# A vision tower's expert layer: gate weights repeated by DMA through memory, one norm factor derived on GpSimd, and a new order of steps

### What is the reference?

```python
def _layernorm(x, axis=-1, eps=1e-05):
    m = jnp.mean(x, axis=axis, keepdims=True)
    v = jnp.var(x, axis=axis, keepdims=True)
    return (x - m) / jnp.sqrt(v + eps)

h = _L0_tok_ref(x, ...)                        # patches times W, plus b
h = h + _L0_attn_ref(_layernorm(h), ...)       # 8 heads, one key of 64 values
h = h + _L0_ffn_ref(_layernorm(h), ...)        # 8 experts, the best 2 of each token
h = h + _L1_attn_ref(_layernorm(h), ...)       # norms its input once more: h = layernorm(x, ln1_g, ln1_b)
h = h + _L1_ffn_ref(_layernorm(h), ...)        # a router picks tokens

def _L0_ffn_ref(x, Wg, bg, W1, b1, W2, b2):
    gate_scores = jnp.einsum('bsd,ed->bse', x, Wg) + bg
    topk_scores, topk_idx = jax.lax.top_k(gate_scores, 2)
    topk_probs = jax.nn.softmax(topk_scores, axis=-1)
    combine = jnp.sum(topk_probs[..., None] * jax.nn.one_hot(topk_idx, 8, dtype=x.dtype), axis=-2)
    out = jnp.zeros_like(x)
    for e in range(8):
        h = jax.nn.relu(jnp.einsum('bsd,hd->bsh', x, W1[e]) + b1[e])
        y = jnp.einsum('bsh,dh->bsd', h, W2[e]) + b2[e]
        out = out + combine[..., e:e + 1] * y
    return out
```

### Which lines change?

The 0/1 matrix, its four products and the four copies are gone. ScalarE stores the 8 rows of turned gate weights, a DMA writes them to memory, and two DMAs read them back, each repeating every second row on 64 partitions (0.8 MB for a pair), into g_sb, a tile pair that the first stage used. VectorE no longer splits the weights into a high and a low part. The statistics of norm "4" are gone: GpSimd computes its factor from the variance and factor of norm "3" (v3 r3 r3 + eps, to the power -0.5), and VectorE applies it with one multiplication in place of four scalings. The lists of steps of all engines are put in another order.

```diff
@@ -43,8 +43,8 @@
 POOL_NORMS = "m3"
-LN = {"a": 3, "m": 4, "3": 3, "4": 3, "5": 3, "6": 3}
-POW = {n: 3 if n in POOL_NORMS else 2 for n in LN}
+LN = {"a": 3, "m": 4, "3": 3, "4": 1, "5": 3, "6": 3}
+POW = {"a": 2, "m": 3, "3": 3, "4": 4, "5": 2, "6": 2}
 DEPTH1 = 5
 WO_AFTER = 3
 FF1_BANK = (1, 7)
...
@@ -206,11 +205,9 @@
         gmax = sb("gmax", [CH, G])
         gexp = sb("gexp", [CH, G, EXPERTS])
         gsum = sb("gsum", [CH, G])
-        comb = sb("comb", [CH, G, EXPERTS])
         comb2 = sb("comb2", [CH, G, 2 * C])
-        comb_t = sb("comb_t", [128, PAIR], F32R)
-
-        comb_b = prob[0][:, :].rearrange("p (q t) -> p q t", q=EP)
+        comb_t = sb("comb_t", [EXPERTS, PAIR])
+
         prod = prob[1][:, :].rearrange("p (q t) -> p q t", q=EP)
         x_m, x_l1, x_l2, x_l3 = (x_parts[:, k * PAIR:(k + 1) * PAIR] for k in range(4))
         turned = prob_t[0][0:CH, 0:3 * G * 2 * C].rearrange("p (k g d c) -> p k g d c", k=3, g=G, d=2)
...
@@ -258,7 +255,7 @@
              "pv_ready pv_kept back_ready ctx_norm ctx_wr0 ctx_wr1 ctx_ld00 ctx_ld01 ctx_ld10 ctx_ld11 wo_ready wo_sum wo_turned wo_added recip_done")
         sems("sp_waits pe_waits dve_waits")
-        sems("xm_t xm_hi xm_split gate_ready gate_link gate_exp comb_ready comb_stored cb_ready cb_stored ff1_ready "
+        sems("xm_t xm_hi xm_split gate_ready gate_link gate_exp comb_ready comb_stored comb_kept comb_ld0 comb_ld1 ff1_ready "
              "relu_done ff2_ready prod_done prod_sum moe_ready moe_added")
         sems("l1_xt l1_hi l1_split l1_k l1_kb l1_klink l1_kexp l1_kt l1_kts l1_q l1_qlink l1_qexp "
...
@@ -444,18 +442,45 @@
             run_lagged(sp, NP, DEPTH1, body1)
-            for j in range(0, NP):
+            def write_comb(j):
+                wait_apart(sp, S["sp_waits"], S["comb_stored"], j + 1)
+                sp.dma_start(comb_dram[j], comb_t[:, :]).then_inc(S["comb_kept"], 16)
+
+            def spread_comb(j):
+
+                sp.wait_ge(S["comb_kept"], 16 * (j + 1))
+                if j < 2:
+                    sp.wait_ge(S["scores_ready"], 16 * NP)
+                else:
+                    sp.wait_ge(S["prod_done"], EP * (j - 1))
+                for r in range(2):
+                    src = comb_dram[j].rearrange("(q r) t -> r q t", r=2)[r].partition_broadcast(C)
+                    sp.dma_start(g_sb[j % 2][r * C:(r + 1) * C, :, :], src).then_inc(comb_ld[j % 2], 16)
+
+            def store_out(j):
                 sp.wait_ge(S["l3_fin"], j + 1)
                 for c in range(2):
                     dst = out.rearrange("(j m) (c p) d -> j c p m d", m=2, c=2)[j, c]
                     sp.dma_start(dst, o_sb[:, 2 * c:2 * c + 2, :]).then_inc(S["l3_stored"], 16)
+
+            def body2(i, live):
+
+                def at(lag, step, *args):
+                    if live(lag):
+                        step(i - lag, *args)
+
+                at(2, spread_comb)
+                at(6, store_out)
+                at(1, write_comb)
+
+            run_lagged(sp, NP, DEPTH, body2)
             sp.wait_ge(S["l3_stored"], 32 * NP)
         @block.gpsimd
         def _(pool):
             k = 0
-            for t, v in ((ident, 0.0), (ident2, 0.0), (tie_tok, TIE), (tie_exp, TIE), (half, -0.5), (eps, EPS), (pick, 0.0)):
+            for t, v in ((ident, 0.0), (ident2, 0.0), (tie_tok, TIE), (tie_exp, TIE), (half, -0.5), (eps, EPS)):
                 nc.gpsimd.memset(t[:], v).then_inc(S["consts_ready"], 1)
                 k += 1
             pool.wait_ge(S["consts_ready"], k)
...
@@ -480,6 +502,21 @@
                 nc.gpsimd.tensor_tensor(ve[n][:, :], mv[n][:, :, 1], eps[:, :], ALU.add).then_inc(S[f"pow_{n}"], 1)
                 pool.wait_ge(S[f"pow_{n}"], POW[n] * j + 1)
                 nc.gpsimd.tensor_tensor(rstd[n][:, :], ve[n][:, :], half[:, :], ALU.pow).then_inc(S[f"pow_{n}"], 1)
+
+            def rstd_twice(j):
+
+                rstd_pow(j, "3")
+                tt = nc.gpsimd.tensor_tensor
+                pool.wait_ge(S["pow_3"], POW["3"] * j + 2)
+                at_least(pool, S["ln_4"], LN["4"] * j)
+                at_least(pool, S["pow_4"], POW["4"] * j)
+                tt(ve["4"][:, :], mv["3"][:, :, 1], rstd["3"][:, :], ALU.mult).then_inc(S["pow_4"], 1)
+                pool.wait_ge(S["pow_4"], POW["4"] * j + 1)
+                tt(ve["4"][:, :], ve["4"][:, :], rstd["3"][:, :], ALU.mult).then_inc(S["pow_4"], 1)
+                pool.wait_ge(S["pow_4"], POW["4"] * j + 2)
+                tt(ve["4"][:, :], ve["4"][:, :], eps[:, :], ALU.add).then_inc(S["pow_4"], 1)
+                pool.wait_ge(S["pow_4"], POW["4"] * j + 3)
+                tt(rstd["4"][:, :], ve["4"][:, :], half[:, :], ALU.pow).then_inc(S["pow_4"], 1)
             def norm_apply(j, n):
...
@@ -511,7 +548,7 @@
                 at_least(pool, S["l3_stored"], 32 * j)
                 nc.gpsimd.tensor_tensor(o_sb[:, :, :], o_t[:, :, :], base3[:, :, :], ALU.add).then_inc(S["l3_fin"], 1)
-            pool.wait_ge(S["consts_ready"], 14)
+            pool.wait_ge(S["consts_ready"], 11)
             def spread_x(j, k):
...
@@ -911,14 +947,6 @@
                     last = nc.tensor.transpose(bank[4][:, g_cols(g)], comb2[:, g, :], ident[0:CH, 0:CH])
                 last.then_inc(S["comb_ready"], 1)
-            def spread_gate(j, ep):
-
-                if ep == 0:
-                    pe.wait_ge(S["comb_stored"], j + 1)
-                else:
-                    pe.wait_ge(S["cb_stored"], EP * j + ep)
-                mm(bank[4][:, 0:PAIR], pick_r[:, ep, :], comb_t[:, :]).then_inc(S["cb_ready"], 1)
-
             def ff1(j, u):
                 for q in (2 * u, 2 * u + 1):
...
@@ -1083,48 +1116,39 @@
                 at(2, ff1, 7)
                 at(5, turn_l3)
                 at(4, l2_in, 0)
+                at(3, l1_kt)
                 at(2, ff2, 2)
                 at(2, ff2, 3)
-                at(3, l1_kt)
+                at(3, l1_g)
                 at(1, gate_mm)
                 at(5, l3_w)
-                at(4, l2_in, 1)
                 at(1, ff1, 0)
                 if i == 1:
                     setup_wx()
+                at(4, l2_in, 1)
+                at(3, l1_qm)
                 at(2, moe_out)
-                at(3, l1_g)
                 at(5, l3_wi)
+                at(1, ff1, 1)
                 at(4, l2_out)
-                at(1, ff1, 1)
-                at(3, l1_qm)
                 at(1, ff1, 2)
+                at(3, l1_mt)
+                at(5, l3_in, 0)
                 at(1, turn_gate)
                 if i == 1:
                     setup_qkv()
-                at(5, l3_in, 0)
-                at(3, l1_mt)
                 at(1, ff1, 3)
                 if i == 1:
                     setup_u()
                     body1(NP + DEPTH1 - 1, lambda lag: lag == DEPTH1)
-                at(1, spread_gate, 0)
+                at(3, l1_attn)
+                at(1, ff2, 0)
+                at(1, ff1, 4)
                 if i == 1:
                     first_of("u")
-                at(3, l1_attn)
-                at(1, ff1, 4)
-                at(1, spread_gate, 1)
-                at(1, ff2, 0)
-                at(1, ff2, 1)
-                at(1, spread_gate, 2)
+                at(5, l3_in, 1)
                 at(2, turn_l1)
                 at(1, ff1, 5)
-                at(5, l3_in, 1)
-                at(3, turn_l2)
-                at(2, l1_k)
-                at(1, spread_gate, 3)
-                at(1, ff1, 6)
-                at(2, l1_q)
             pe.wait_ge(S["exp_done"], 16 * NP)
             run_lagged(pe, NP, DEPTH, body2, 0, 2)
...
@@ -1244,13 +1268,8 @@
             def store_comb(j):
                 act.wait_ge(S["comb_ready"], j + 1)
-                at_least(act, S["cb_ready"], EP * j)
-                nc.scalar.activation(comb_t[:, :], bank[4][:, 0:PAIR], ACT.Copy).then_inc(S["comb_stored"], 1)
-
-            def store_gate(j, ep):
-                act.wait_ge(S["cb_ready"], EP * j + ep + 1)
-                at_least(act, S["prod_done"], EP * (j - 1) + ep + 1)
-                nc.scalar.activation(comb_b[:, ep, :], bank[4][:, 0:PAIR], ACT.Copy).then_inc(S["cb_stored"], 1)
+                at_least(act, S["comb_kept"], 16 * j)
+                nc.scalar.activation(comb_t[:, :], bank[4][0:EXPERTS, 0:PAIR], ACT.Copy).then_inc(S["comb_stored"], 1)
             def k_bias_add(j):
                 act.wait_ge(S["l1_k"], j + 1)
...
@@ -1310,23 +1329,26 @@
                     if live(lag):
                         step(i - lag, *args)
-                at(3, hi_l2)
-                at(1, store_gate, 3)
+                at(1, relu, 10)
+                at(1, relu, 11)
+                at(5, l3_gelu, 1)
+                at(2, k_bias_add)
                 at(1, relu, 12)
                 at(1, relu, 13)
+                at(3, hi_l2)
                 at(2, k_exp)
                 at(1, relu, 14)
+                at(4, hi_l3)
+                at(1, relu, 15)
                 at(2, q_exp)
```

(96 more changed lines are left out.)

### Where does the old version spend its time?

How to read it: one execution, slowest core, us unless ns; L and a number is a source line. 1 busy time by engine, 2 the same in 40 slices (tenths; PEclk the granted TensorE clock), 3 DMA queues, 4 the chain that set the end, 5 groups by cost and what they waited for, 6 DMA issues and landing times.

```text
span 1839.1 us, 42512 instructions
## 1 busy us (share of the span) xinstructions
PE 1728.6 (94%) x13900; PEld 1263.7 (69%) x13900; DVE 1442.8 (78%) x4940; ACT 1307.1 (71%) x3834; POOL 965.3 (52%) x978
## 2 busy tenths in 40 slices
PE   4999899899999999999989999999999999999976
PEld 3666667667667667667655777777777777777755
DVE  4667777777777777777756899999999999999973
ACT  0677577576776776776746788888888888888852
POOL 4555254444544544544215566666666666666642
PEclk8999999999999999999989999999999999999975
DMA  8574545556556546546220000000000000000000
GB/s 118 85 127 100 101 100 110 102 99 122 110 100 122 112 98 123 110 99 124 72 55 1 1 6 6 4 6 6 6 6 4 6 6 6 6 4 6 6 6 7
DMA packets 138857, 105.16 MB, mean 57 GB/s; under 512 B 45264, under 2 KB 125968, under 8 KB 138640
## 3 DMA queue, kind: packets, MB, share of 16 engines
q1 hardware_dynamic: 132656, 100.57, 28.4%
q10 hardware_dynamic: 5984, 1.89, 0.8%
HBM read 70.31 MB, written 32.11 MB: 56 GB/s over the span
## 4 chain that ended last, share of the span: by engine, by line
PE 60%; DVE 24%; ACT 7%; issue 6%; SPq 1%; DMA 1%; POOL 1%; DVEq 0%; ACTq 0%; POOLq 0%
PE bank L623 42%; PE bank L747 11%; DVE st L1477 4%; PE bank L769 3%; DVE prob_t L1493 3%; DVE prob_t L1711 2%; DVE mv L1481 2%; PE bank L699 2%; ACT L1264 2%; ACT hid L1242 2%; DVE n L1493 2%; DVE ctx_sb L1360 2%; DVE prob L1621 1%; DVE x_parts L1360 1%; DVE m_bd L1703 1%
## 5 line engine op out<-in xcount | busy, mean ns | idle before, releaser
L1157 ACT ACTIVATE prob<-bank,nmax 98x196 f32<-98x196 f32 x1024 | 421.4, 434 | 62.5 <-DVE nmax L1508 60.8
L526 POOL COPY hid<-x_sb 48x1568 f32<-48x1568 f32 x128 | 392.8, 3068 | 99.3 <-DVE y_a L1493 80.9
L1508 DVE TENSOR_REDUCE nmax<-bank 98x2 f32<-98x392 f32 x512 | 264.5, 558 | 99.8 <-PE bank L623 99.8
L1242 ACT ACTIVATE hid<-bank,b_c 128x392 f32<-128x392 f32 x512 | 274.4, 583 | 72.9 <-PE bank L623 70.2
L747 PEld LDWEIGHTS bank<-ident,prob 98*98 98x98 f32 x2048 | 179.2, 128 | 80.3 <-issue 46.0
L747 PE MATMUL bank<-ident,prob 98*98 98x98 f32 x2048 | 223.2, 252 | 10.6 <-DVE prob_t L1519 10.3
L623 PE MATMUL bank<-x_a,g_sb 64*98 64x196 f32 x2048 | 217.4, 341 | 6.0 <-ACT prob L1157 2.4
L1157 ACT ACTIVATION_READ_ACCUMULATOR prob<-bank,nmax 98x1 f32 x1024 | 222.2, 217 | 0.0
L623 PEld LDWEIGHTS bank<-x_a,g_sb 64*98 64x98 f32 x2048 | 159.9, 163 | 69.7 <-issue 55.1
L1168 ACT ACTIVATE prob_t<-bank 98x392 f32<-98x392 f32 x256 | 128.9, 503 | 103.5 <-PE bank L747 103.5
L480 POOL TENSOR_TENSOR ve_a<-mv_a,eps 98x4 f32<-98x4 f32 x32 | 6.4, 199 | 362.0 <-DVE mv_a L1481 362.0
(11 more groups left out here) (242 smaller groups left out, 3785.8 us busy)
## 6 DMA issues: line engine op xcount, KB each, us to landing
x_sb<-in_x_dram SPq DMA_DIRECT2D x189, 196.0 KB, 5.9
ctx_scratch<-ctx_sb SPq DMA_DIRECT2D x128, 196.0 KB
ctx_r<-ctx_scratch SPq DMA_DIRECT2D x64, 392.0 KB, 4.4
v_scratch<-v_lin SPq DMA_DIRECT2D x32, 98.0 KB, 2.1
v_tok<-v_scratch SPq DMA_DIRECT2D x64, 49.0 KB
out_dram<-ctx_sb SPq DMA_DIRECT2D x64, 49.0 KB
x_sb<-in_x_dram ACTq DMA_DIRECT2D x3, 196.0 KB, 7.4
ctx_r<-in_L_ffn_W_dram SPq DMA_DIRECT2D x2, 192.0 KB
```

What stands on the lines that cost most here:

```text
L526: nc.gpsimd.tensor_copy(dst, src[:, :, :, HALF_PX * half:HALF_PX * (half + 1)])\
L1157: last = nc.scalar.activation(prob[c][0:CH, n * TOK:(n + 1) * TOK], bank[b][0:CH, i * TOK:(i + 1) * TOK], ACT.Exp, bias=nmax[c][:, n:n + 1 ...
L1242: nc.scalar.activation(hid[:, ep % 2, q % 4, :], bank[FF1_BANK[q % 2]][:, 0:PAIR], ACT.Relu, bias=b1_c[:, q:q + 1]).then_inc(S["relu_done" ...
L1508: V.tensor_reduce(nmax[c][:, n:n + 3:2], bank[slot_banks("q", j, s // 2)[k % 2]][0:CH, 0:PAIR].rearrange("p (n t) -> p n t", n=2), AX_X, A ...
```

### What were the times without the change?

| | before |
|---|---|
| time, median of 3 runs | 1842.06 us (1841.2 to 1843.24) |
| profiled execution | 1840.83 us, span 1839.1 us |
| granted TensorE clock, mean | 0.97 |
| TensorE busy | 1728.6 us (94%) |
| VectorE busy | 1442.8 us (78%) |
| ScalarE busy | 1307.1 us (71%) |
| GpSimd busy | 965.3 us (52%) |

### Faster or slower?

Run time went down by 3.4%.

The changed kernel takes 1779.26 us, median of 4 runs (1778.66 to 1782.59), against 1842.63 us for the kernel before on the same chip. The ratio is 0.9661, 95% interval 0.9644 to 0.9678: 63 us faster. The forecast was 1801 us in a range of 1778 to 1832.

A forecast was written before the change was run, and what follows sets the result against it. The prediction took VectorE to bound the second stage, with TensorE also nearly full. VectorE losing 1.7 us and TensorE 1.5 a pair cut the period to about 24.4 us, 1.3 times 32 or 42 us: 1801 us, range 1778 to 1832.

The forecast's parts named there:

- the sum: Second stage, per pair: VectorE loses about 1.7 us, TensorE 1.5; period falls 1.3 us, times 32 pairs 42 us.
- The way through memory: Gate weights written and read back: some 6 us for 0.8 MB, about ten us between making and use, little waiting.
- A little is lost to the chain of waits and the new order: Second stage: a small loss from waits and reordered steps, which the prediction said it could not price.
- its 1 us of idle time a pair: TensorE's own order in the second stage: hardly 1 us idle per period.
- the 1.7 us: VectorE's predicted loss of work for each pair, from norm statistics, gate-weight operations and scalings: about 1.7 us.
- The two small operations on the gate weights: VectorE, each pair: two small operations removed, with their gaps about 0.4 us.
- Four scalings made one: VectorE, fourth norm: four scalings of 0.34 us become one operation estimated at 0.75 us, 0.3 us less.
- The strongest way to the other side: First weighing, heading VectorE's order, waits for broadcast or TensorE: 2.0 us a pair, 1865 us; chance of slower 0.11.

### Why was the prediction right, and where its sum was too small?

The direction and the range were right (1779.3 us in 1778 to 1832, at the very edge), the size was not: 42 us forecast, 63 measured. That the time fell inside the range is in part luck, since at least half of the gain came from the new order of steps, which the sum had counted as a small loss.

- **Main cause.** TensorE sets the end in the second stage, and two things lowered its time for a pair (392 tokens) from 25.7 to 23.74 us: the four products that repeated the gate weights left it, and the new order let it run without a gap, busy 200 of 200 us where it was 191.8. The removals by themselves, with the lists of steps in the old order, gave nothing: 1841.1 us. In the old order with only the first two pairs' weights read back from memory, so without the transfers' latency, the kernel took 1813.0 us (ratio 0.9870, 24 us gained); the changed kernel, new order and all transfers, took 1779.3 us.
- **The sum: TensorE loses 1.5 us a pair, VectorE 1.7, and the period falls by 1.3, which is 42 us.** In the old order, with the transfers' latency taken off, the removals are worth 24 us, 0.8 us a pair. TensorE's busy time fell by 0.9 us a pair and not by the 1.5 us that four products last (191.8 / 200 x 25.7 = 24.6 before, 23.74 after). The products do count: put back in the new order, they cost 53 us. The derived norm factor gave 16 us by itself in the old order and was worth 38 us in the new, though with places for the old steps that were chosen by hand and not tuned.
- **The way through memory: about ten us between making and use, so little waiting.** Right for the new order: the write is issued at 1410.11 us, the two reads from 1411.52 us on take about 5 us each, and VectorE starts the first weighing at 1420.89 us. Taking nearly all broadcasts away changed nothing there (1781.6 us). In the old order VectorE came to the weighing 6.3 us after the weights were stored, the way through memory took 7.8, and the wait stood on the chain of each pair. The lead is the new order's doing, and it is worth about 22 us.
- **"A little is lost to the chain of waits and the new order".** This is the step that failed. Nothing was lost; with only the first two pairs' weights read back in both, the new order was 32 us faster than the old (1781.6 against 1813.0 us), 1.1 us a pair. The sum had left TensorE its 1 us of idle time a pair; it went to zero.
- **VectorE** lost more than the 1.7 us: 24.2 us of work a pair before (188.1 / 200 x 25.7) and 21.1 after (178.05 / 200 x 23.74). Most of that is not the order's doing: with both replacements in the old order it was 21.1 us too (165.8 / 200 x 25.5), and 22.1 with only the first two pairs' weights read back (178.0 / 200 x 24.85). The two small operations on the gate weights had been put at 0.4 us and took 0.8 in the kernel before, one of them 0.6 by itself:

```profile
L1360 DVE TENSOR_TENSOR comb<-comb 98x32 f32<-98x32 f32 x16 | 9.7, 608 | 0.6
```

  Four scalings made one saved 0.4 us (1.1 to 0.66), not 0.3; the forecast's own figures, four of 0.34 us against 0.75, would give 0.6, and only the scalings' busy time of 1.1 gives its 0.3. One part that no line of the diff removes is the scalings of the other norms and the corrections of the query scores, together 4.3 us a pair before and 3.1 after.
- **What carries the order's 32 us stays open.** In the old order with only the first two pairs' weights read back, a pair took 24.85 us, with TensorE 0.6 us idle, and those two kinds of VectorE operation took 4.5 us a pair against 3.1. One of them stood on the chain that ended last and took 1.07 us where the changed kernel takes 0.29:

```profile
1415.24 1.07 DVE ql L1377
```

  That makes it a candidate, and the places of TensorE's steps are another. GpSimd's new list alone, put into that kernel, moved nothing (1814.4 us).
- **The strongest way to the other side**, the first weighing at the head of VectorE's list waiting for the broadcast (1865 us), did not come. Such a wait, 1.7 us a pair, is what the old order had, where the weighing stands at the end of the list.

### What carries over to other kernels?

Moving work from an engine to a DMA buys engine time with latency, here four products of 0.38 us on TensorE for 7.8 us of way through memory. It paid only where the list of steps left that much between maker and user, so the reordering is part of the change and not a finish. When two engines are both within a tenth of full, do not add up what each loses: take one replacement out at a time in the final order, since a piece there can be worth more than it was in the old one (38 against 16 us for the norm). An engine with idle time can still hold the limiting one up, if its work stands right ahead of a step that the other waits for: the norm's statistics, on a VectorE that was 11% idle, cost 38 us.

### What did the runs show of the hardware?

VectorE corrects the query scores twice in a pair, each time on 98x128 elements. That took 0.29 us in the changed kernel and 0.69 us on average in the old order with both replacements, 0.30 for one and 1.08 for the other. One case of the latter, from the timeline (start, length, engine):

```profile
1402.72 1.02 POOL L586 TENSOR_TENSOR prob<-prob 128x392 f32<-128x392 f32 x1
...
1402.82 1.08 DVE L1375 TENSOR_TENSOR ql<-ql,qmax 98x128 f32<-98x128 f32 x1
```

GpSimd's addition began 0.10 us ahead, and VectorE's operation ended 0.16 us after it. The Trainium skill, SBUF — State Buffer, section "Who interferes with whom", says that a VectorE instruction with two SBUF inputs contends with a GpSimd instruction that reads SBUF, through a read interface that both share; by that rule, the trace agrees, with 1.08 us against 0.29. The scalings on 98x128 elements took 0.478 us before, 0.377 after and 0.341 in the old order with both replacements, so their length does not go with the order of the lists alone.

Also, 392 KB written over 64 partitions from four rows of 1568 bytes took 5.2 us in the median in the changed kernel (4.4 to 6.0, from 1200 to 1600 us), with two such reads side by side. Leaving out 60 of these reads, 24 MB, moved nothing else that can be measured (1779.3 us with them, 1781.6 without).
